# Identity and causal mask made on GpSimd, relative weights as a transfer of their own, and a new order of the first loads

## What was changed

- The identity (float32 and float32r) and the mask tile `hide4` are made on GpSimd by three affine selects over a tile of zeros. The constants `ident`, `keep` and `later` are loaded no more, 192 KB less in all.
- The relative weights (64 KB) and the head mask (4 KB) are two transfers on ScalarE's queue, and the rest of the rows stays one on SyncE's.
- `nA` is the relative weights with sqrt(16) put in above the diagonal by one affine select on GpSimd; the softmax scale moves into the exponential and the negated maximum.
- SyncE's queue: the attention weights follow the tokens, then context, cross-attention weights, biases, rows, constants, and the rest as before.

```diff
-N_CONST = _lay(CONST_AT, (("ident", P), ("hmask", HC), ("keep", P), ("later", P), ("means", 2 * P), ("trim", P), ("tri16", NE * NE), ("ones", P)))
-N_FIRST = CONST_AT["keep"][0]
+N_CONST = _lay(CONST_AT, (("ident", P), ("hmask", HC), ("means", 2 * P), ("trim", P), ("tri16", NE * NE), ("ones", P)))
+N_MADE = CONST_AT["hmask"][0]
+N_FIRST = CONST_AT["means"][0]
...
             load(X[:, :, :], "x", "ld_x")
-            sp.dma_start(const[:, 0:N_FIRST], A["const"][:, 0:N_FIRST]).then_inc(S["ld_const"], DMA)
             sp.dma_start(aw[:, 0:2], A["aw"][:, 0:2]).then_inc(S["ld_aw"], DMA)
             sp.dma_start(aw[:, 2:4], A["aw"][:, 2:4]).then_inc(S["ld_aw2"], DMA)
-            load(rows[:, :], "rows", "ld_rows")
+            load(ctxT[:, :, :, :], "ctxT", "ld_ctx")
+            load(xw[:, :, :, :], "xw", "ld_xw")
+            load(cols[:, :], "cols", "ld_cols")
+            sp.dma_start(rows[:, P:], A["rows"][:, P:]).then_inc(S["ld_rows"], DMA)
             sp.dma_start(const[:, N_FIRST:], A["const"][:, N_FIRST:]).then_inc(S["ld_const2"], DMA)
-            load(ctxT[:, :, :, :], "ctxT", "ld_ctx")
-            load(cols[:, :], "cols", "ld_cols")
-            load(xw[:, :, :, :], "xw", "ld_xw")
             load(mw[:, :, :, :], "mw", "ld_m")
...
-            gp.memset(xq[:, 0, 0, :], 0.0).then_inc(S["filled"], 1)
+            zeros = xq[:, 0, 0, :]
+            gp.memset(zeros, 0.0).then_inc(S["filled"], 1)
             gp.memset(mhalf[:, :], -0.5).then_inc(S["filled"], 1)
+            gp.wait_ge(S["filled"], 1)
+            gp.affine_select(ident, zeros, [[-1, P]], ALU.not_equal, 1.0, base=0, channel_multiplier=1)\
+                .then_inc(S["masks"], 1)
+            gp.affine_select(ident_r, zeros, [[-1, P]], ALU.not_equal, 1.0, base=0, channel_multiplier=1)\
+                .then_inc(S["masks"], 1)
+            gp.affine_select(hide4, over(zeros, 1, 4), [[0, 4], [-1, P]], ALU.is_ge, -FAR, base=0, channel_multiplier=1)\
+                .then_inc(S["masks"], 1)
             gp.memset(va[:, :, :, HD:VW], 1.0).then_inc(S["filled"], 1)
             gp.memset(vx[:, :, :, HD:VW], 0.75).then_inc(S["filled"], 1)
             gp.wait_ge(S["filled"], 2)
             for t in range(T):
                 ln(L_A, t)
+            gp.wait_ge(S["ld_const"], 2 * DMA)
+            gp.affine_select(nA[:, :], row("rel"), [[-1, P]], ALU.is_ge, float(HD) ** 0.5, base=0, channel_multiplier=1)\
+                .then_inc(S["rel"], 1)
...
-            def a_mask():
-                act.wait_ge(S["ld_const"], DMA)
-                act.wait_ge(S["ld_const2"], DMA)
-                act.activation(ident_r, ident, ACT.Copy)
-                act.activation(hide4, over(later, 1, 4), ACT.Copy, scale=-FAR).then_inc(S["a_mask"], 1)
...
-                    k = act.activation(sc[:, t, h, :], sc[:, t, h, :], ACT.Exp, bias=low[:, t, h:h + 1], scale=1.0)
+                    k = act.activation(sc[:, t, h, :], sc[:, t, h, :], ACT.Exp, bias=low[:, t, h:h + 1],
+                                       scale=float(HD) ** -0.5)
...
-            act.wait_ge(S["ld_const"], DMA)
+            act.dma_start(rows[:, 0:P], A["rows"][:, 0:P]).then_inc(S["ld_const"], DMA)
+            act.dma_start(const[:, N_MADE:N_FIRST], A["const"][:, N_MADE:N_FIRST]).then_inc(S["ld_const"], DMA)
...
             a_keys(0)
-            a_mask()
             a_exp(0,0)
...
-                pe.wait_ge(S["a_mask"], 1)
+                pe.wait_ge(S["masks"], 3)
...
-            pe.wait_ge(S["ld_const"], DMA)
+            pe.wait_ge(S["masks"], 1)
             for t in range(T):
                 ln_T(L_A, t)
...
-                dv.wait_ge(S["ld_const"], DMA)
+                dv.wait_ge(S["ld_const"], 2 * DMA)
                 dv.wait_ge(S["a_q_ps"], t + 1)
...
-                dv.wait_ge(S["rel"], 2)
+                dv.wait_ge(S["rel"], 1)
...
-                dv.tensor_scalar(low[:, t, 4 * g:4 * g + 4], top[:, t, 4 * g:4 * g + 4], -1.0, None, ALU.mult)\
+                dv.tensor_scalar(low[:, t, 4 * g:4 * g + 4], top[:, t, 4 * g:4 * g + 4], -float(HD) ** -0.5, None,
+                                 ALU.mult)\
...
-            def rel_scale():
-
-                dv.wait_ge(S["ld_rows"], DMA)
-                dv.wait_ge(S["ld_const2"], DMA)
-                dv.scalar_tensor_tensor(out=nA[:, :], in0=row("rel"), scalar=float(HD) ** -0.5, in1=keep,
-                                        op0=ALU.mult, op1=ALU.mult).then_inc(S["rel"], 1)
-                dv.wait_ge(S["rel"], 1)
-                dv.tensor_tensor(nA[:, :], nA[:, :], later, ALU.add).then_inc(S["rel"], 1)
...
             a_split(0,0)
-            rel_scale()
             a_split(0,1)
```

More of the change, by code:

```diff
@@ L70 @@
 ln_stats ln_aggr ln_var ln_rstd ln_xn ln_T_ps ln_T biased x_done
-rel
-a_q_ps a_kv_ps a_kT a_qT a_qh a_kh a_v a_mask a_s_ps a_top a_low a_exp a_pT_ps a_pT a_o_ps a_inv a_ctx a_cT_ps a_cT a_out_ps
+masks rel
+a_q_ps a_kv_ps a_kT a_qT a_qh a_kh a_v a_s_ps a_top a_low a_exp a_pT_ps a_pT a_o_ps a_inv a_ctx a_cT_ps a_cT a_out_ps
 x_k_ps x_k x_v_ps x_v x_vl_ps x_vl x_sig x_sigmoid  x_bias
@@ L147, in row @@
             return rows[:, at:at + n]
-        ident, hmask, keep, later, means, trim, ones = (const_of(n) for n in (
-            "ident", "hmask", "keep", "later", "means", "trim", "ones"))
+        ident, hmask, means, trim, ones = (const_of(n) for n in ("ident", "hmask", "means", "trim", "ones"))
         tri16 = const_of("tri16").rearrange("p (a b) -> p a b", a=NE)
@@ L409, in _ @@
                 ln(L_A, t)
+            gp.wait_ge(S["ld_const"], 2 * DMA)
+            gp.affine_select(nA[:, :], row("rel"), [[-1, P]], ALU.is_ge, float(HD) ** 0.5, base=0, channel_multiplier=1)\
+                .then_inc(S["rel"], 1)
             def a_keys_by_head(c):
-                gp.wait_ge(S["ld_const"], DMA)
+                gp.wait_ge(S["ld_const"], 2 * DMA)
                 gp.wait_ge(S["a_kT"], 2)
@@ L1448, in x_values @@
                 dv.wait_ge(S["vlow_filled"], 8)
+                dv.wait_ge(S["ld_rows"], DMA)
                 dv.wait_ge(S["x_v_ps"], 1)
@@ L1921, in constants @@
         "hmask": p // HD == np.arange(HC)[None, :],
-        "keep": k <= p,
-        "later": k > p,
         "means": np.concatenate([(p // 2 ** n == k % LV[n]) / 2 ** n for n in (1, 2)], axis=1),
```

## What the kernel has to compute

```python
def _layernorm(x, axis=-1, eps=1e-05):
    m = jnp.mean(x, axis=axis, keepdims=True)
    v = jnp.var(x, axis=axis, keepdims=True)
    return (x - m) / jnp.sqrt(v + eps)

def _L0_attn_ref(x, Wq, Wk, Wv, Wo, bo, rel_emb):
    NUM_HEADS = 16
    CLIP = 16
    ...
    r = jnp.arange(s)
    dist = jnp.clip(jnp.abs(r[None, :] - r[:, None]), 0, CLIP)
    a_k = rel_emb[dist]
    scores = jnp.einsum('bhqd,bhkd->bhqk', q, k) * a_k
    causal = jnp.triu(jnp.ones((s, s), dtype=bool), k=1)
    scores = jnp.where(causal, -jnp.inf, scores)
    attn = jax.nn.softmax(scores / np.sqrt(hd), axis=-1)
    ctx = jnp.einsum('bhqk,bhkd->bqhd', attn, v)
    ctx = ctx.transpose(0, 2, 1, 3).reshape(b, s, h * hd)
    return ctx @ Wo + bo
x = x + _L0_attn_ref(_layernorm(x, axis=-1), ...)
```

## Where the time went without the edit

| | |
|---|---|
| median of 3 runs | 187.41 us (187.26 to 187.63) |
| span of the profiled execution, slowest core (0) | 186.2 us |
| spans of the eight cores | 183.1 to 186.2 us |
| granted TensorE clock, core 0 / core 4 / core 5 | 0.982 / 1.000 / 1.000 |
| busy share: TensorE, VectorE, ScalarE, GpSimd | 89%, 69%, 54%, 48% |
| bytes moved by DMA | 16.20 MB |

### Profiler output for the unedited kernel

The page is one execution under the profiler, slowest core; times in us unless marked ns, Lnnn a source line. Parts: engine busy times, 40 slices in busy tenths (PEclk is TensorE's granted clock), DMA queues, the critical chain, the costliest instruction groups (busy, mean ns, idle before and its releaser), DMA issues.

```text
span 186.2 us, 3436 instructions; the slowest of 8 cores (183.1 to 186.2 us)
## 1 busy us (share of the span) xinstructions
PE 166.1 (89%) x1146; PEld 145.5 (78%) x1146; DVE 128.1 (69%) x367; ACT 100.8 (54%) x265; POOL 89.9 (48%) x116
## 2 busy tenths in 40 slices
PE   7766999989899999988799797999998799999664
PEld 7656988768668799967799696999996696799632
DVE  4416583595886965474986799999988269558462
ACT  0301686447377987734776663877743276520520
POOL 1200696050356383293288898799932404023423
PEclk9997899996999999999999999999999999999999
DMA  5999999997000005810000000000000000000001
GB/s 150 208 304 308 334 341 362 312 320 253 33 0 0 4 4 158 250 60 0 0 2 4 0 0 0 4 0 2 5 0 0 4 0 0 0 4 0 0 2 56
DMA packets 4097, 16.20 MB, mean 87 GB/s; under 512 B 976, under 2 KB 1392, under 8 KB 3056
## 3 DMA queue, kind: packets, MB, share of 16 engines
q1 hardware_dynamic: 4080, 15.99, 27.5%
HBM read 15.72 MB, written 0.26 MB: 86 GB/s over the span
## 4 chain that ended last, share of the span: by engine, by line
PE 59%; DVE 15%; POOL 9%; DMA 6%; issue 5%; ACT 2%; SPq 1%; DVEq 0%; POOLq 0%; ACTq 0%
PE PS L876 15%; PE PS L1180 10%; DMA on_chip_const<-const 6%; PE PS L1195 6%; PE PS L1056 6%; POOL on_chip_halves L452 4%; PE PS L1019 3%; PE PS L1038 3%; DVE on_chip_xn L1402 3%; POOL on_chip_halves L458 2%; PE PS L932 2%; PE PS L925 2%; PE PS L945 2%; POOL on_chip_ln_rs L392 2%; PE PS L1272 2%
## 5 line engine op out<-in xcount | busy, mean ns | idle before, releaser
L1180 PE MATMUL PS<-on_chip_halves 128*128 128x256 f32 x258 | 34.5, 284 | 0.9 <-POOL on_chip_halves L452 0.8
L1180 PEld LDWEIGHTS PS<-on_chip_halves 128*128 128x128 f32 x258 | 32.3, 191 | 1.5 <-POOL on_chip_halves L452 1.5
L452 POOL TENSOR_TENSOR on_chip_halves<-on_chip_e_gu,on_chip_halves 128x512 fp32r<-128x512 f32 x16 | 21.5, 1342 | 3.4 <-ACT on_chip_halves L645 3.4
L1195 PE MATMUL PS<-on_chip_halves 128*128 128x256 f32 (+1 forms) x132 | 19.6, 286 | 3.8 <-DVE on_chip_halves L1704 2.5
L1195 PEld LDWEIGHTS PS<-on_chip_halves 128*128 128x128 f32 (+1 forms) x132 | 17.2, 191 | 4.5 <-issue 3.0
L392 POOL TENSOR_TENSOR on_chip_ln_rs<-on_chip_ln_varsb,on_chip_mhalf 128x1 f32<-128x1 f32 x12 | 6.9, 578 | 27.7 <-DVE on_chip_ln_varsb L1397 27.6
L1704 DVE TENSOR_TENSOR on_chip_halves<-on_chip_work,on_chip_halves 128x256 fp32r<-128x256 f32 (+1 forms) x22 | 15.6, 710 | 1.9 <-ACT on_chip_halves L754 1.9
L1718 DVE SCALAR_TENSOR_TENSOR on_chip_X<-PS,on_chip_comb_sb,on_chip_X 128x256 f32<-128x256 f32 x34 | 14.8, 475 | 0.3 <-PE PS L1195 0.3
L754 ACT ACTIVATE on_chip_halves<-on_chip_work 128x256 fp32r<-128x256 f32 (+1 forms) x22 | 9.1, 412 | 10.7 <-DVE on_chip_work L1699 10.7
L458 POOL TENSOR_TENSOR on_chip_halves<-on_chip_e_dn,on_chip_halves 128x256 fp32r<-128x256 f32 x16 | 14.6, 914 | 0.0
L568 ACT ACTIVATE on_chip_work<-on_chip_work,on_chip_low 128x128 f32<-128x128 f32 x32 | 10.2, 390 | 7.5 <-DVE on_chip_low L1429 7.5
(11 more groups left out here) (204 smaller groups left out, 416.7 us busy)
## 6 DMA issues: line engine op xcount, KB each, us to landing
on_chip_e_gu<-e_gu SPq DMA_DIRECT2D x4, 1024.0 KB, 24.9
on_chip_e_dn<-e_dn SPq DMA_DIRECT2D x4, 512.0 KB, 27.3
on_chip_s_gu<-s_gu SPq DMA_DIRECT2D x1, 1408.0 KB, 17.5
on_chip_aw<-aw SPq DMA_DIRECT2D x2, 512.0 KB, 7.0
on_chip_xw<-xw SPq DMA_DIRECT2D x1, 1024.0 KB, 13.5
on_chip_mw<-mw SPq DMA_DIRECT2D x1, 1024.0 KB, 15.1
on_chip_late<-l_vg SPq DMA_DIRECT2D x1, 1024.0 KB, 7.7
on_chip_s_dn<-s_dn SPq DMA_DIRECT2D x1, 768.0 KB, 20.6
```

Of the source, the lines that this page charges most:

```text
L452: gp.tensor_tensor(half_of(wgu_low[b % NW], b), gate_up_of(b), half_of(wgu_high[b % NW].bitcast(F32), b), ALU.subtract).then_inc(S["w_low" ...
L1180: m = pe.matmul(ps, half_of(w[b % NW], b)[:, g, c, :], x[:, c, :, :].rearrange("p t k -> p (t k)"), start=(i == 0), stop=(i == len(steps) ...
L1195: m = pe.matmul(ps, h[0:n, b % NW, t * P:(t + 1) * P], w[0:n, b % NDN], start=(i == 0 and b in (0, *range(NS, NB))), stop=(i == len(halves ...
```

## Forecast, written ahead of the run

The chain was taken to run through the second constant transfer, then to 36 us almost wholly through TensorE. Masks 2.1, attention weights 0.4 and clock 0.7 sum to 3.2 us, so 184.2 us, range 182.4 to 186.2 us.

## Timing with the edit

The kernel now needs 0.99% less time.

| | before | after |
|---|---|---|
| median of 8 runs | 187.38 us | 185.66 us |
| ratio, with 95% interval | | 0.9901 (0.9873 to 0.9928) |
| profiled execution: span of the slowest core (its own time) | 186.2 us (not recorded) | 183.8 us (185.55) |
| mean span of the eight cores in that profile (each core from its first to its last instruction) | 184.48 us | 182.18 us |

The kernel is faster by 187.38 x 0.0099 = 1.9 us (1.3 to 2.4 us). In two of the eight runs after, and in some of the experiments' runs, cores of a die were granted only about 0.83 of the clock over the whole execution (203 us); such cores are left out of every comparison and every mean here.

A forecast was written before the change was run, and what follows sets the result against it.

The forecast's parts named there:

- The wait for the masks goes: Before the first attention scores: masks made on GpSimd end TensorE's 2.08 us idle time, counted as 2.1 us.
- The attention weights come earlier: At the kernel's start: weights move one place forward; 0.4 us back of TensorE's 1.05 us wait for their second half.
- The clock: Right behind the mask wait: the granted clock's fall, 1.7 us of TensorE's work, may mostly not come; 0.7 us counted.
- The way to the other side: Slow GpSimd selects, first reciprocal root some 3 us late, transposes slip, contention or clock fall in cross-attention: 188.3 us; slower 0.07.
- Context and cross-attention weights earlier are worth nothing: Loads behind the attention weights: earlier arrival gains nothing by itself, as no wait on them shows in the chain.

## Looking back

### Why the prediction was right in kind, and too large by 1.3 us

**The main cause.** The kernel became 1.9 us faster (ratio 0.9901, 0.9873 to 0.9928) because its first score matmul no longer waits for masks made out of a loaded constant. Before, ScalarE had the masks ready at 14.7 to 16.3 us on the eight cores; after, GpSimd has them at 2.3 us on each. The matmul started at 15.46 us on average over the cores before and at 13.10 us after, and behind it each core takes 168.3 to 168.8 us in both kernels, or 169.9 to 170.7 us where the clock falls later (a fall is a stretch in which TensorE's granted clock is at its lower level). With a wait for a later transfer added to the changed kernel, which held this matmul until 16.82 us on average, the mean span of the cores rose from 182.4 to 186.5 us and the kernel took 1.012 (1.008 to 1.0159) of the time before. With only the old order of the loads behind the attention weights put back, it still took 0.9923 (0.9893 to 0.9953).

**How the 2.36 us of the start divide.** The first score matmul starts 0.67 to 0.68 us after the start of the last key product where nothing waits: on all eight cores after, and on cores 2, 6 and 7 before. On the other five cores before it started 2.84 to 3.68 us after it. That is 1.58 us of waiting for the masks on average over the eight. The other 0.78 us lies ahead of that product, which started at 13.20 us before and at 12.42 us after. This part is not steady: in four more profiles of kernels with the same transfers up to there it started at 12.44, 13.09, 13.29 and 13.40 us. What the earlier attention weights give of it is not shown, as no run moved them alone.

**The wait for the masks goes (2.1 us): right.** On core 0 the 2.08 us idle time is gone. GpSimd's three selects took 1.22 us where 2 us had been estimated, and were done at 2.31 us.

**The attention weights come earlier (0.4 us): right in direction, with a counterpart that was not forecast.** On core 0 TensorE's wait for the second half fell from 1.05 to 0.34 us and the product behind it starts 0.85 us earlier, twice what was counted; on average the gain ahead of the masks is the unsteady 0.78 us above. The other way, the transfers on ScalarE's queue ran beside that of the tokens: the first statistics of the tokens started 0.37 us later on average (3.69 to 4.06 us), and at 3.60 us with the two transfers moved behind the weights in SyncE's queue.

**The clock (0.7 us): right on core 0, and partly given back elsewhere.** The fall behind the mask wait cost core 0 1.71 us of TensorE's speed but only about 0.7 us of its span (its time behind the first scores went from 170.7 to 170.0 us, with one more fall somewhere from 39 to 47 us in both). The greater part of it was hidden behind GpSimd. Counted from its first scores, core 0 before was 1.62 us behind core 4, which had no fall, when VectorE came to the second group of scores, and 0.53 us behind at the third. In between, on both cores, a small VectorE instruction ended only with a GpSimd instruction of 1.90 us, which began 0.54 us later on core 0 (rows in the last section). All eight cores together had eight falls' worth before (1.71 us each, two on cores 0, 1 and 7) and six after. Cores 0, 1 and 3 got theirs at 38 to 43 us. The windows of core 0 after (stretch, its us, busy us of PE, PEld, DVE, ACT, POOL, granted clock, DMA share, GB/s):

```profile
36.00:37.00 1.00, 0.99 (x10) 0.89 (x8) 1.00 (x1) 0.60 (x1) 1.00 (x1) 1.00 0.83 233
37.00:38.00 1.00, 0.12 (x1) 0.13 (x2) 1.00 (x4) 0.00 (x0) 0.67 (x1) 1.00 1.01 365
38.00:39.00 1.00, 1.00 (x11) 1.00 (x11) 0.97 (x10) 0.48 (x2) 0.00 (x0) 1.00 1.01 369
39.00:40.00 1.00, 1.00 (x8) 1.00 (x8) 0.96 (x4) 1.00 (x4) 0.00 (x0) 0.62 1.06 382
```

TensorE was nearly idle from 37 to 38 us (busy 0.12 us), fully busy in the next one, and the clock fell in the one after that. The Trainium skill ("TensorE: Matmul & The Clock Gate", Part 1) has the clock follow how busy TensorE has been recently, and the point where it changes vary from run to run. The cores' traces agree: one program, and falls in different places or none.

**The step that failed: the sum of one core was taken for the time of the slowest.** The terms for the masks, the weights and the clock, 2.1 + 0.4 + 0.7 = 3.2 us, were read from core 0, then the slowest, and there they were even too small: it won 4.0 us (3.3 us at the start of the scores, 0.7 us behind it). The time is that of whichever core is last, and that became core 6. Cores 2, 6 and 7 before did not wait for the masks: they had waited 2.3 to 3.4 us for the first attention weights, had run the first products with them at the lower clock, and came to the first scores 0.1 to 0.3 us after the masks were ready. A core of that kind keeps its start under the change when its weights or its clock are late again. Core 6 started its scores at 15.26 us before, with one fall ahead of them, and at 15.29 us after, with a shorter wait for the weights (2.55 to 0.64 us) but two falls. So the slowest core moved from 186.2 to 183.8 us, not to 182.2 us. Which core is last changes with the falls: in the six executions of the changed kernel that count here, the slowest span was 183.2 to 184.0 us, on cores 1, 3, 5, 6 and 7. That the early fall holds such cores now is likely, not shown: with a longer warm-up no core had an early fall and none started its scores later than 13.55 us, but in a second profile of the changed kernel none started later than 13.83 us either.

**The way to the other side: wrong.** Selects several times slower than the elementwise rate did not come; the 128x512 one took 0.64 us where the elementwise product of that size on the same engine took 1.34 us.

**Context and cross-attention weights earlier are worth nothing: right as far as it can be seen, but not for the reason given.** The reason was that no wait on them shows before. Once the scores start earlier, TensorE can come to these weights before they land: with the old order of the loads one of eight cores did, and waited 0.77 us, until 17.66 us. Its time behind the first scores was 168.5 us all the same, and the mean of all cores was not longer (168.9 us, 169.3 us in the changed kernel on another chip). Whether the new order gives some tenths of a microsecond elsewhere is open.

### What to carry to other kernels

A small constant that can be made on chip (an identity, a triangle mask) should not queue behind megabytes of weights: making it took 1.2 us of an idle engine, while the transfer landed at 14.6 us. With eight cores, read the start of the bounding stage on every core before summing a gain: the term of the slowest core is only worth the distance to the next core, which may be bound by something else. The profile can also hide a wait: where it names no transfer, compare the landing time with the start of the instruction. Clock falls are part of the sum, but as a lottery between cores; idle time taken away in one place can show up as a fall in another.

### What was not expected of the hardware

One clock fall took the same amount, 1.70 to 1.72 us of TensorE's speed, on most cores that had one, in every kernel and at every place; twice or three times that on some.

A tiny VectorE instruction can take as long as the GpSimd instruction beside it. The timeline of the kernel after, core 6:

```profile
19.66 1.90 POOL L424 TENSOR_TENSOR on_chip_work<-on_chip_kT,on_chip_const 128x1024 f32<-128x1024 f32 x1 [11.18 <-ACT on_chip_kT L552]
...
19.79 1.80 DVE L1434 TENSOR_SCALAR on_chip_low<-on_chip_top 128x4 f32<-128x4 f32 x1
```

The same 128x4 instruction took 0.17 us at 17.77 us, with GpSimd idle; here it ends 0.03 us after GpSimd's. This stands on the chain of waits of that core, and it happens in both kernels (1.79 us at 19.75 us on core 6 before). The Trainium skill ("SBUF — State Buffer", "SBUF: two separate sides") describes a port pair that VectorE and GpSimd lock for a whole instruction, the other one blocking, and the trace agrees with it.

It also hides delays of TensorE. The kernel before, core 0, which had a clock fall from 16 to 20 us and started its scores at 15.51 us, and core 4, without a fall, which started at 14.76 us:

```profile
20.33 1.90 POOL L414 TENSOR_TENSOR on_chip_work<-on_chip_kT,on_chip_const 128x1024 f32<-128x1024 f32 x1 [14.30 <-ACT on_chip_kT L542]
20.57 0.29 DVE L1425 CUSTOM_DVE_ANT_0 on_chip_work<-PS,on_chip_nA 128x128 f32<-128x128 f32 x1 [1.97 <-PE PS L925]
...
21.54 0.71 DVE L1429 TENSOR_SCALAR on_chip_low<-on_chip_top 128x4 f32<-128x4 f32 x1
```

```profile
18.20 0.29 DVE L1425 CUSTOM_DVE_ANT_0 on_chip_work<-PS,on_chip_nA 128x128 f32<-128x128 f32 x1 [0.88 <-PE PS L925]
...
19.04 1.90 POOL L414 TENSOR_TENSOR on_chip_work<-on_chip_kT,on_chip_const 128x1024 f32<-128x1024 f32 x1 [13.25 <-ACT on_chip_kT L542]
...
19.17 1.80 DVE L1429 TENSOR_SCALAR on_chip_low<-on_chip_top 128x4 f32<-128x4 f32 x1
```

On both cores the small VectorE instruction ends 0.02 to 0.03 us after GpSimd's. Core 0 came to it later and waited less, 0.71 us instead of 1.80 us, so 1.1 us of its clock fall did not reach what follows.
